# An attention loop with the pixel products half a pair later, and a reordered end of a retention pipeline

## What was changed

In the attention loop, TensorE's pixel and output products of a pair are taken one body later, and the projection two; the second image's scores are split in two pieces, and the lists of ScalarE and VectorE are reordered to match. At the end of the retention, GpSimd's addition of `sb2` goes behind the sum with the gate, VectorE takes two of the four tiles of the last second normalisation, and the softmax is taken in two parts (24 tiles, then 8), with the searched copy of the probabilities written before the stored one. Each hunk's changed lines, with one line around them:

```diff
 MID = T // 2
+PARTS = ((0, TG * (NG - 2)), (TG * (NG - 2), NP))
...
 sp.wait_ge(h_copied, NP)
-sp.wait_ge(hn_ready, NG)
-sp.wait_ge(pr_ready, 1)
+sp.wait_ge(hn_ready, NG + 1)
+sp.wait_ge(pr_ready, 4)
 sp.dma_start(prob_rows.rearrange("(i p) c -> p i c", p=T2), rows[:, :, :]).then_inc(table_out, 16)
...
     r = rstd[(g + 1) % 2][:, LN2]
-    for u in range(TG):
+    for u in range(TG if g < NG - 1 else TG // 2):
         ins = nc.gpsimd.tensor_scalar(rows[:, TG * g + u, 0:D], h_all[:, TG * g + u, :], r[:, u:u + 1], nmr[(g + 1) % 2][:, 1, u:u + 1],
...
     ins.then_inc(hn_ready, 1)
-    pool.wait_ge(hn_ready, g + 1)
+def add_sb2(g):
+    pool.wait_ge(hn_ready, g + 1 if g < NG - 1 else NG + 1)
     hg = h_all[:, TG * g:TG * g + TG, :]
...
         sum_gate(i - 1)
+    if i >= 2:
+        add_sb2(i - 2)
...
-def body(i, first=False, last=False):
-    exps(2 * i + 1, 1, range(0, 2))
+def body(j, first=False, second=False, last=False):
     if not first:
-        relu(2 * i - 1)
-    exps(2 * i + 1, 1, range(2, 3))
+        copy_px(2 * j - 2, 0)
+        exps(2 * j, 0)
+    exps(2 * j + 1, 1, range(0, 1))
+    if not first:
+        relu(2 * j - 2, second)
+    exps(2 * j + 1, 1, range(1, 2))
+    if not first:
+        copy_px(2 * j - 1, 1)
     if not last:
-        copy_q(i + 1)
-    exps(2 * i + 1, 1, range(3, CH))
-    copy_px(2 * i, 0)
+        copy_q(j + 1)
+    exps(2 * j + 1, 1, range(2, 4))
     if not last:
-        copy_g_mid(i + 1)
-        exps(2 * i + 2, 0, range(0, 1))
-    relu(2 * i, first)
-    if not last:
-        exps(2 * i + 2, 0, range(1, 2))
-    copy_px(2 * i + 1, 1)
-    if not last:
-        exps(2 * i + 2, 0, range(2, CH))
+        copy_g_mid(j + 1)
+    if not first:
+        relu(2 * j - 1)
+    exps(2 * j + 1, 1, range(4, CH))
...
 body(0, first=True)
-with act.Fori(1, NP - 1) as i:
-    body(i)
+body(1, second=True)
+with act.Fori(2, NP - 1) as j:
+    body(j)
 body(NP - 1, last=True)
-relu(2 * NP - 1)
+for b in range(2):
+    copy_px(2 * NP - 2 + b, b)
+    relu(2 * NP - 2 + b)
...
     nc.scalar.copy(logit[:, TG * g:TG * g + TG, :], bank[2][0:T2, 0:TG * E].rearrange("p (u e) -> p u e", u=TG)).then_inc(lg_done, 1)
+def exp_logits(r):
+    act.wait_ge(lx_ready, r + 1)
+    lo, hi = PARTS[r]
+    nc.scalar.activation(logit[:, lo:hi, :], logit[:, lo:hi, :], ACT.Exp).then_inc(le_ready, 1)
...
         silu(i - 1)
+    if i == NG:
+        exp_logits(0)
     if ahead:
...
-act.wait_ge(lx_ready, 1)
-nc.scalar.activation(logit[:], logit[:], ACT.Exp).then_inc(le_ready, 1)
+exp_logits(1)
...
-def body(i, p, first=False, last=False):
-    add_bias(2 * i + 1, 1, first=first, chunks=range(0, 2))
-    row_sums(2 * i, 0, 1)
-    turn_probs(2 * i, 0, 0, first=first)
-    add_bias(2 * i + 1, 1, chunks=range(2, 4))
-    row_sums(2 * i, 0, 2)
-    turn_probs(2 * i, 0, 1)
-    add_bias(2 * i + 1, 1, chunks=range(4, 5))
+def body(j, p, first=False, last=False):
+    add_bias(2 * j + 1, 1, first=first, chunks=range(0, 1))
+    row_sums(2 * j, 0, 1)
+    add_bias(2 * j + 1, 1, chunks=range(1, 3))
+    row_sums(2 * j, 0, 2)
+    turn_probs(2 * j, 0, 0, first=first)
+    add_bias(2 * j + 1, 1, chunks=range(3, 4))
+    turn_probs(2 * j, 0, 1)
+    row_sums(2 * j + 1, 1, 0)
     if not first:
-        hard_swish(2 * i - 1, 1 - p, 1)
-    row_sums(2 * i + 1, 1, 0)
-    turn_probs(2 * i, 0, 2)
-    row_sums(2 * i + 1, 1, 1)
-    row_sums(2 * i + 1, 1, 2)
+        hard_swish(2 * j - 2, 1 - p, 0)
+    add_bias(2 * j + 1, 1, chunks=range(4, CH))
+    turn_probs(2 * j, 0, 2)
+    turn_probs(2 * j + 1, 1, 0, first=first)
     if not last:
-        copy_g(i + 1, 0)
-        copy_g(i + 1, 2)
+        copy_g(j + 1, 0)
+        copy_g(j + 1, 2)
     if not first:
-        take_h(i - 1)
-    for t in range(3):
-        turn_probs(2 * i + 1, 1, t, first=first)
+        hard_swish(2 * j - 1, 1 - p, 1)
+    row_sums(2 * j + 1, 1, 1)
     if not last:
-        add_bias(2 * i + 2, 0)
-    hard_swish(2 * i, p, 0)
+        add_bias(2 * j + 2, 0)
+    row_sums(2 * j + 1, 1, 2)
+    turn_probs(2 * j + 1, 1, 1)
     if not last:
-        row_sums(2 * i + 2, 0, 0)
+        row_sums(2 * j + 2, 0, 0)
+    if not first:
+        take_h(j - 1)
+    turn_probs(2 * j + 1, 1, 2)
...
 body(NP - 1, 1, last=True)
-hard_swish(2 * NP - 1, 1, 1)
+for b in range(2):
+    hard_swish(2 * NP - 2 + b, 1, b)
 dve.wait_ge(px_copied, 2 * NP)
...
     dve.wait_ge(h2_done, g + 1)
+n_steps = 0
+m = [n_steps]
+def then(ins):
+    m[0] += 1
+    ins.then_inc(step, 1)
+    dve.wait_ge(step, m[0])
+def less_max(r):
+    lo, hi = PARTS[r]
+    dve.wait_ge(lg_done, hi // TG)
+    then(nc.vector.tensor_reduce(lmax[:, lo:hi], logit[:, lo:hi, :], AX.X, ALU.max))
+    nc.vector.tensor_tensor(logit[:, lo:hi, :], logit[:, lo:hi, :], lmax[:, lo:hi].unsqueeze(2).to_broadcast([T2, hi - lo, E]),
+                            ALU.subtract).then_inc(lx_ready, 1)
+def probabilities(r):
+    lo, hi = PARTS[r]
+    n = hi - lo
+    dve.wait_ge(le_ready, r + 1)
+    then(nc.vector.tensor_reduce(lsum[:, lo:hi], logit[:, lo:hi, :], AX.X, ALU.add))
+    then(nc.vector.reciprocal(lsum[:, lo:hi], lsum[:, lo:hi]))
+    nc.vector.tensor_tensor(prob_j[:].rearrange("p j (c e) -> p c j e", e=E)[:, lo // TG:hi // TG],
+                            logit[:, lo:hi, :].rearrange("p (c j) e -> p c j e", j=TG),
+                            lsum[:, lo:hi].rearrange("p (c j) -> p c j", j=TG).unsqueeze(3).to_broadcast([T2, n // TG, TG, E]),
+                            ALU.mult).then_inc(pr_ready, 1)
+    nc.vector.tensor_tensor(rows[:, lo:hi, D:ROW], logit[:, lo:hi, :], lsum[:, lo:hi].unsqueeze(2).to_broadcast([T2, n, E]),
+                            ALU.mult).then_inc(pr_ready, 1)
+def second_norm_half():
+    g = NG - 1
+    dve.wait_ge(rstd_ready, NG + 3)
+    r = rstd[NG % 2][:, LN2]
+    for u in range(TG // 2, TG):
+        ins = nc.vector.tensor_scalar(rows[:, TG * g + u, 0:D], h_all[:, TG * g + u, :], r[:, u:u + 1], nmr[NG % 2][:, 1, u:u + 1],
+                                      ALU.mult, ALU.add)
+    ins.then_inc(hn_ready, 1)
...
         moments(i + 2, mean_var1)
+    if i == NG:
+        less_max(0)
     if i >= 1:
...
     root(i)
-n_steps = 0
-m = [n_steps]
-def then(ins):
-    m[0] += 1
-    ins.then_inc(step, 1)
-    dve.wait_ge(step, m[0])
-dve.wait_ge(lg_done, NG)
-then(nc.vector.tensor_reduce(lmax[:], logit[:], AX.X, ALU.max))
-nc.vector.tensor_tensor(logit[:], logit[:], lmax[:].unsqueeze(2).to_broadcast([T2, NP, E]), ALU.subtract).then_inc(lx_ready, 1)
-dve.wait_ge(le_ready, 1)
-then(nc.vector.tensor_reduce(lsum[:], logit[:], AX.X, ALU.add))
-then(nc.vector.reciprocal(lsum[:], lsum[:]))
-nc.vector.tensor_tensor(rows[:, :, D:ROW], logit[:], lsum[:].unsqueeze(2).to_broadcast([T2, NP, E]), ALU.mult).then_inc(pr_ready, 1)
-dve.wait_ge(pr_ready, 1)
-nc.vector.tensor_copy(prob_j[:].rearrange("p j (c e) -> p c j e", e=E),
-                      rows[:, :, D:ROW].rearrange("p (c j) e -> p c j e", j=TG)).then_inc(pr_ready, 1)
+second_norm_half()
+probabilities(0)
+less_max(1)
+probabilities(1)
 then(nc.vector.memset(thr[:], 0.0))
...
-def q_product(i, p, first=False, second=False):
+def q_product(i, p, first=False):
...
-def body(i, p, first=False, last=False):
-    s_product(2 * i + 1, 1, p)
+def body(j, p, first=False, second=False, last=False):
     if not first:
-        pe.wait_ge(a_ready, 2 * i - 1)
-        o_product(2 * i - 1, 1)
+        px_product(2 * j - 2, 0, 1 - p, j - 1, first=second)
+        s_product(2 * j, 0, p, j)
+    if not first and not second:
+        project(j - 2, p)
+    s_product(2 * j + 1, 1, p, chunks=range(0, 4))
+    if not first:
+        if not second:
+            pe.wait_ge(h_copied, j - 1)
+        o_product(2 * j - 2, 0)
+        px_product(2 * j - 1, 1, 1 - p, j - 1)
     if not last:
-        q_product(i + 1, 1 - p)
-    px_product(2 * i, 0, p, i, first=first)
+        q_product(j + 1, 1 - p)
+    s_product(2 * j + 1, 1, p, chunks=range(4, CH))
+    if not first:
+        pe.wait_ge(a_ready, 2 * j - 1)
+        o_product(2 * j - 1, 1)
     if not last:
-        g_product(i + 1)
-    if not first:
-        project(i - 1, 1 - p)
-    if not last:
-        s_product(2 * i + 2, 0, 1 - p, i + 1)
-    if not first:
-        pe.wait_ge(h_copied, i)
-    o_product(2 * i, 0)
-    px_product(2 * i + 1, 1, p, i)
+        g_product(j + 1)
...
 body(0, 0, first=True)
-body(1, 1)
+body(1, 1, second=True)
 with pe.Fori(1, NP // 2 - 1) as j:
...
 body(NP - 1, 1, last=True)
+px_product(2 * NP - 2, 0, 1, NP - 1)
+project(NP - 2, 0)
+pe.wait_ge(h_copied, NP - 1)
+o_product(2 * NP - 2, 0)
+px_product(2 * NP - 1, 1, 1, NP - 1)
 pe.wait_ge(a_ready, 2 * NP - 1)
...
 def turn_hn(g):
-    pe.wait_ge(hn_ready, g + 1)
+    pe.wait_ge(hn_ready, g + 1 if g < NG - 1 else NG + 1)
     if g + 2 < NG:
...
 shared_hidden(0, 3)
-pe.wait_ge(pr_ready, 2)
+pe.wait_ge(pr_ready, 3)
 for j in range(TG):
```

## The computation

```python
# 1. attention of 49 query points over 196 pixels, 64 images, 12 heads
kv = linear_bn(x, kv_w, ...).reshape(64, 196, 12, 32 + 64)      # k, v
q = linear_bn(xs, q_w, ...).reshape(64, 49, 12, 32)             # xs: every second row and column of x
attn = softmax(einsum('bqhd,bkhd->bhqk', q, k) * scale + bias)
out = hard_swish(einsum('bhqk,bkhd->bqhd', attn, v))
h = linear_bn(out, proj_w, ...)                                 # 64 x 49 tokens of 128

# 2. retention, with a residual
l = layernorm(h)
ret = einsum((einsum(l @ W_Q, l @ W_K) / 4) * decay, l @ W_V)   # 8 heads of 16
h = h + silu(l @ W_G + group_norm(ret)) @ W_O

# 3. experts that choose their tokens, with a residual
n = layernorm(h)
probs = softmax(n @ gate_w)                                     # 3136 tokens x 16 experts
scores, idx = top_k(probs.T, 196)
routed = scatter_add(idx, expert_mlp(n[idx]) * scores)
return h + routed + gelu(n @ sw1 + sb1) @ sw2 + sb2
```

## Baseline

| what | value |
|---|---|
| time, median of 3 runs | 817.86 us (816.3 to 820.21) |
| the profiled execution: its time, its span | 818.68 us, 816.9 us |
| TensorE matmul (PE) busy | 673.8 us, 82% |
| VectorE (DVE) busy | 444.7 us, 54% |
| ScalarE (ACT) busy | 363.2 us, 44% |
| GpSimd (POOL) busy | 264.2 us, 32% |
| chain of waits that ended last, by engine | PE 55%, DVE 21%, issue 8%, POOL 6%, DMA 4%, ACT 3% |

### Its profile

How to read it: one execution, slowest core, us unless ns; L and a number is a source line. 1 busy time by engine, 2 the same in 40 slices (tenths; PEclk the granted TensorE clock), 3 DMA queues, 4 the chain that set the end, 5 groups by cost and what they waited for, 6 DMA issues and landing times.

```text
span 816.9 us, 28306 instructions
## 1 busy us (share of the span) xinstructions
PE 673.8 (82%) x10694; PEld 585.5 (72%) x10694; DVE 444.7 (54%) x1867; ACT 363.2 (44%) x1103; POOL 264.2 (32%) x457
## 2 busy tenths in 40 slices
PE   4989898989899898989898957899957997767671
PEld 4878787878888888888888844666745776656661
DVE  6566666665656565656565742665535788311110
ACT  1264546464646465555555525655413332132230
POOL 2042323232333323232323210213131110677774
PEclk9999999999999999999999979798856999698986
DMA  8821313131323222222222100000002510255531
GB/s 205 179 69 46 88 43 87 43 87 43 80 50 78 52 72 58 70 59 64 66 61 69 36 1 2 2 3 3 2 2 62 160 31 11 72 118 117 142 65 17
DMA packets 38480, 51.38 MB, mean 63 GB/s; under 512 B 12800, under 2 KB 28591, under 8 KB 38429
## 3 DMA queue, kind: packets, MB, share of 16 engines
q1 hardware_dynamic: 33308, 47.24, 23.0%
q0 software_dynamic: 5120, 3.42, 3.0%
HBM read 45.61 MB, written 5.02 MB: 62 GB/s over the span
## 4 chain that ended last, share of the span: by engine, by line
PE 55%; DVE 21%; issue 8%; POOL 6%; DMA 4%; ACT 3%; DVEq 1%; SPq 1%; POOLq 0%; ACTq 0%
PE psum L1120 17%; PE psum L1105 10%; PE psum L1127 6%; DVE probs L733 5%; DVE p_t L746 3%; PE psum L1135 3%; POOL out_dram L436 3%; PE psum L1091 3%; PE psum L1338 2%; DMA idx_b<-in_idx_dram 2%; DVE a_t L769 1%; PE psum L1470 1%; PE psum L1280 1%; POOL tok L428 1%; PE psum L1304 1%
## 5 line engine op out<-in xcount | busy, mean ns | idle before, releaser
L380 POOL TENSOR_SCALAR probs<-probs,p_rec 128x196 f32<-128x196 f32 (+1 forms) x320 | 132.3, 428 | 317.4 <-DVE p_rec L760 317.4
L464 ACT ACTIVATE probs<-probs,neg_max 128x196 f32<-128x196 f32 (+1 forms) x320 | 143.3, 451 | 100.0 <-DVE neg_max L733 100.0
L1120 PE MATMUL psum<-p_t,x_b 32*97 32x160 f32 (+1 forms) x3584 | 140.9, 300 | 48.5 <-DVE p_t L746 48.5
L1120 PEld LDWEIGHTS psum<-p_t,x_b 32*97 32x97 f32 x3584 | 123.9, 161 | 55.2 <-DVE p_t L746 32.0
L733 DVE CUSTOM_DVE_ANT_0 probs<-psum,bias_neg 128x196 f32<-128x196 f32 (+1 forms) x320 | 97.0, 345 | 59.6 <-PE psum L1105 58.9
L1105 PE MATMUL psum<-x_t,g_t 97*128 97x196 f32 (+1 forms) x640 | 122.6, 340 | 0.7 <-DVE g_t L752 0.7
L1105 PEld LDWEIGHTS psum<-x_t,g_t 97*128 97x128 f32 (+1 forms) x640 | 102.9, 185 | 8.3 <-issue 6.1
L746 DVE STREAM_TRANSPOSE p_t<-probs 128x448 f32<-128x448 f32 (+1 forms) x192 | 99.1, 542 | 0.9
L482 ACT COPY px_t<-psum 97x640 f32<-97x640 f32 x64 | 44.3, 692 | 104.9 <-PE psum L1120 104.9
L752 DVE COPY g_t<-psum 97x392 f32<-97x392 f32 x64 | 33.2, 561 | 80.6 <-PE psum L1091 80.6
L1135 PEld LDWEIGHTS psum<-px_t,v_aug 97*64 97x64 f32 x1536 | 50.0, 137 | 18.8 <-issue 18.2
(11 more groups left out here) (207 smaller groups left out, 1016.3 us busy)
## 6 DMA issues: line engine op xcount, KB each, us to landing
x_b<-in_x_b_dram SPq DMA_DIRECT2D x128, 169.8 KB, 3.3
w<-in_w_dram SPq DMA_DIRECT2D x32, 256.0 KB
x_t<-in_x_t_dram SPq DMA_DIRECT2D x32, 147.0 KB, 2.7
idx_b<-in_idx_dram SPq DMA_DIRECT2D x7, 525.2 KB
prob_rows<-rows SPq DMA_DIRECT2D x1, 1764.0 KB
out_dram<-out_g SPq DMA_DIRECT2D x8, 196.0 KB
x_s<-in_x_s_dram SPq DMA_DIRECT2D x32, 36.8 KB, 3.1
b<-in_b_dram SPq DMA_DIRECT2D x16, 49.0 KB
```

What stands on the lines that cost most here:

```text
L380: ins = nc.gpsimd.tensor_scalar(probs[0:m, kp, c, 0:N], probs[0:m, kp, c, 0:N], p_rec[0:m, kp, c:c + 1], 0.0, ALU.mult, ALU.add)
L464: nc.scalar.activation(probs[0:m, kp, c, 0:N], probs[0:m, kp, c, 0:N], ACT.Exp, bias=neg_max[0:m, kp, c:c + 1], scale=-1.0, accum_out=p_su ...
L1120: ins = nc.tensor.matmul(px_bank[r][0:CA, 0:n * SQ], x_b[p][SQ * r:SQ * (r + 1), b, j, :], p_t[b][SQ * r:SQ * (r + 1), 0:n, j * SQ:(j + 1) ...
```

## Timing with the edit

The kernel now needs 6.8% less time.

The changed kernel takes 763.45 us (median of 4 runs, 760.74 to 767.73) against 817.11 us before (also 4 runs): a ratio of 0.9321, 95% interval 0.9282 to 0.9359, or 54 us less. The prediction was 780 us, with a range of 772 to 796: the right way, and too little. The profiled execution has a span of 761.2 us (before: 816.9). For the experiments the kernel before was run again, 13 times, with a median of 819.87 us; their ratios go by that series. One run of the retention's part (822.35 us, over 1.5% above the fastest of its kernel) counts as disturbed and is left out of its ratio.

A forecast was written before the change was run, and what follows sets the result against it. The prediction took TensorE to bound the attention, and one chain the end of the retention. It summed 818 - 33 (attention waits) - 5 (retention) = 780 us, 8 times in 10 between 772 and 796.

The forecast's parts named there:

- its one wait: Attention, TensorE: a pair's first-image pixel product waits for its transposed probabilities; 29 waits, 37.7 us, 1.40 of a pair's 13.83.
- the copies of g and the transposes: Attention: transposes end about 1 us (first image) and 2 us (second) before their pixel products; copies lie under the moved product.
- The way to the other side: Attention: VectorE reaches the copies of g late, next scores wait, a pair loses 1.8 us; 825 us, chance of slower 0.04.
- the attention's term: Attention loop: 33 of the 37.7 us of recorded TensorE waits taken as won.
- The forecast's own 12.5 us a pair: Attention loop: TensorE runs nearly back to back after the change, at about 12.5 us a pair.
- The deduction: Attention loop: one more split product costs perhaps 0.1 us a pair, so 33 of 37.7 us are taken as won.
- The retention's 5 us: End of the retention, all in one chain: 1.6 + 0.8 + 2.8 = 5 us; search and experts move up with it.
- 1.6 (the addition of `sb2`): End of the retention: the addition leaves the chain in the last step, 1.26 us, and partly in the step before; 1.6 us.
- 0.8 (half of the last normalisation): End of the retention: half of the last normalisation, 1.75 us, goes to another engine; 0.8 us.
- 2.8 (the softmax): Behind the last logits: the softmax shrinks from 4.4 to 1.6 us, its last part being a quarter as wide; 2.8 us.

## Looking back

### Why the forecast of 780 us had the right mechanism and too small a size

**The main cause.** The kernel went from 817 to 763 us, and 49 of these 54 us come from the attention loop: with the attention part of the change alone it took 770.4 us against 819.9. In each pair of images TensorE had stood idle until VectorE had transposed the first image's probabilities, 37.7 us in 29 waits between 60 and 460 us. With the pixel products half a pair later these transposes end before they are needed, no such wait is left, and pairs take 12.20 and 12.31 us in turn in place of 13.83 and 13.66. In the kernel before, the chain of waits left TensorE for 3.8 us of the pair shown, to run through VectorE's bias, transposes and a hard-swish in their fixed order. That this order held TensorE up is shown for 0.44 of the 1.40 us of a wait: with the awaited transpose taken ahead of a hard-swish and a reciprocal, and nothing else changed, the wait fell by 0.44 us, the pair by 0.43, the kernel by 15 us. For the rest of the wait the order is argued from the chain.

**What was right.** That TensorE bounds the attention, that its one wait would go, that the copies of g and the transposes would lie under the moved products, and that no new wait would take its place. The room is smaller than forecast: around 400 us the first image's last transpose ends 0.5 us before its pixel product starts (forecast: 1), the second's 1.3 us (forecast: 2), and the copies of g 0.7 us before the next scores. The way to the other side (VectorE late for the copies of g, 825 us) didn't come up: over the steady pairs TensorE's waits have no row at all.

**The step that failed** is the size of the attention's term. The forecast took the 37.7 us of recorded waits, took off 0.1 us a pair for a score product that is split in two, and entered 33 us as won. Run alone, the attention part gave 49 us (45 to 54), 16 more. Per pair, 33 us over 32 pairs are 1.03 us, and the mean pair became 1.49 us shorter, from 13.75 to 12.26. The forecast's own 12.5 us a pair, set against the mean of 13.75, would have given 1.25 x 32 = 40 us. In the profiles the last projection starts 47.9 us earlier, and four things make up most of the way from 33 to there.

- Waits outside the window. The 37.7 us were read from a 400 us window, which holds 29 of the 32 pairs. Over the whole attention there are 32 such waits of 40.4 us, beside one of 8.1 at its end to which one of 7.1 answers in the changed kernel: 2.7 us more.
- The deduction, 4.7 us. Of it 0.1 x 32 = 3.2 us are the split, and the other 1.5 had no reason given. The split costs nothing: the score products of a pair, each from its start to its successor's, sum to 3.60 us before and 3.61 now, and with the split undone in the changed kernel a pair is 0.13 to 0.19 us longer (766.95 us in all).
- A pair without the wait is shorter than its recorded idle time says. Four pairs with waits from 1.40 down to 0.78 us, two of the kernel before and two of the one with only VectorE's order changed, are 12.43 or 12.44 us plus the wait, so by that line a pair without one would take 12.43; they take 12.20 and 12.31, on average 0.17 less, or some 5 us over 30 pairs. The starts of the products show where the 0.23 of the shorter pair lies. Before, the query product (209.16) ran its 0.92 us to the end and the wait followed; now its successor starts 0.75 us after it (0.17 less). The projection's slot went from 215.63 - 214.24 = 1.39 to 1.32 us (0.07), with another product behind it.
- A dip of the clock. The profile of the kernel before has one pair of 15.50 us, 1.7 us longer than its like: between 182 and 186 us the granted clock was 0.62; in the 6 us ahead of it TensorE had been busy for 4.92 us, at 1.00. The changed kernel's profile has no such pair. Whether the timed runs have it is not shown.

```profile
209.16 0.92 PE L1080 MATMUL psum<-x_s,wq_t 97*96 97x98 f32 x8
...
214.24 1.55 PE L1127 MATMUL psum<-proj,a_t 128*98 128x128 f32 x12
215.63 1.82 PE L1105 MATMUL psum<-x_t,g_t 97*128 97x196 f32 x10
```

The page Perfetto Trace Analysis of the Trainium skill, section Identifying the Most-Contended Engine, says that matmul busy time is a poor measure of how near TensorE is to its limit, as matmuls are pipelined, and points to the share of the peak rate that the matmuls reach and to the weight loads' share instead. The trace agrees: 362 of 400 us busy left 9.4% to win, and the mean pair became 10.8% shorter; the weight loads went from 82% of the stretch to 91%.

**The retention's 5 us** agree with the time: alone, that part gave 3 to 9 us. Its terms were 1.6 (the addition of `sb2`), 0.8 (half of the last normalisation) and 2.8 (the softmax). Between the two profiled executions, the last two ways from the norms to the gated sum's SiLU fell by 0.4 and 0.8 us (4.44 to 4.02, 4.42 to 3.58), that from the last norms to the logits by 1.6 (5.17 to 3.56), and that from the logits to the copied probabilities by 2.5 (5.27 to 2.74). Then 0.8 us were given back (2.99 to 3.78): the first threshold product stands in TensorE's list behind shared products that wait for ScalarE's GELU, and these now come last. That the softmax is no longer what the search waits for was not foreseen. These are the sizes at the clock that each execution had, so that the terms are not confirmed one by one: from the last norms to the logits the granted clock was 0.50 before and 0.75 now.

**What stays open.** How much of the retention's gain is the clock was not tried, and it is not small. From the last logits to the first result of the search, the kernel before, the kernel with the attention part alone (its end is that of before) and the changed kernel have these rows:

```profile
622.98:631.24 8.26, 6.43 (x24) 3.50 (x25) 6.04 (x16) 6.49 (x10) 0.00 (x0) 0.77 0.34 94
```

```profile
575.51:586.10 10.59, 8.85 (x23) 5.43 (x24) 6.05 (x17) 6.24 (x10) 0.00 (x0) 0.50 0.49 132
```

```profile
570.74:577.26 6.52, 4.97 (x24) 3.00 (x25) 4.07 (x17) 4.42 (x9) 0.00 (x0) 1.00 0.45 124
```

The same old end takes 8.26 us at a mean granted clock of 0.77 and 10.59 at 0.50, the lower level (1.2 GHz; 10.58 us, also at 0.50, in the kernel with only VectorE's order changed), so the new end's gain there is 1.7 us or 4.1, and the 0.8 us given back holds only against the first. All three traces with the new end have 1.00 and 6.52 us in it. In the 13 us ahead of it TensorE had been busy alike, at 0.50, in the first two (9.42 of 13.0 us, 9.41 of 13.5), and why the clock rose earlier in one is not known. From the end of the attention to the last logits, kernels with the old end take 130.6 to 132.5 us at a mean granted clock of 0.76 to 0.78, those with the new one 126.0 to 126.3 at 0.80. And 1.7 of the span's 55.7 us lie behind the first result of the search; from its last result to the end, the kernels of this study vary between 143.7 and 146.9 us whatever their end of the retention.

### What to carry to other kernels

Read a wait's worth from the period of the loop, start to start and averaged over its bodies, not from the sum of recorded idle times: here the product ahead of the wait gave 0.17 us more, as its successor now starts before its recorded end, and the mean pair gave 1.49 us where the recorded wait was 1.31. Where an engine works down a fixed list, look at what stands ahead of the awaited instruction: taking a transpose ahead of a hard-swish and a reciprocal gave 15 us, and moving the consumer half a period later gave 49. After a shortened end, ask what the next consumer waits for now, and compare the granted clock of the stretches before a gain is put down to the edit: the same old end took 8.26 and 10.59 us.

### What the runs showed of the hardware that was not expected

Some operations of VectorE that read two tensors were held while GpSimd added two tensors. In the kernel before, the same small operation of the search takes 0.16 us by itself and 0.55 when GpSimd is adding, until that ends (636.45 + 1.27 = 637.72 us; 637.19 + 0.55 = 637.74):

```profile
634.41 0.16 DVE L948 TENSOR_TENSOR cand<-thr,digits 128x4 int32<-128x4 int32 x1
...
636.45 1.27 POOL L415 TENSOR_TENSOR out_g<-out_g,h_all 98x512 f32<-98x512 f32 x1 [15.21 <-ACT out_g L630]
...
637.19 0.55 DVE L948 TENSOR_TENSOR cand<-thr,digits 128x4 int32<-128x4 int32 x1
```

In the changed kernel the moved addition of `sb2` meets the first part of the softmax in the same way. The write of `prob_j` takes 1.29 us beside it, where that of `rows`, of as many elements, takes 0.55 behind it. The layout of `prob_j` is not the reason: for the last 8 tiles, with GpSimd idle, the two writes take 0.29 and 0.28 us. A reciprocal, with one input, takes 0.30 us beside GpSimd, no more than the 0.35 us for a third more elements in the kernel before with GpSimd idle:

```profile
568.55 1.27 POOL L408 TENSOR_TENSOR h_all<-h_all,sb 98x512 f32<-98x512 f32 x1
568.60 0.30 DVE L951 RECIPROCAL lsum<-lsum 98x24 f32<-98x24 f32 x1
568.94 1.29 DVE L952 TENSOR_TENSOR prob_j<-logit,lsum 98x384 f32<-98x384 f32 x1
...
570.15 0.55 DVE L956 TENSOR_TENSOR rows<-logit,lsum 98x384 f32<-98x384 f32 x1
```

It cost nothing here, as both writes ended by 570.70 us and the last logits came at 570.74. The page SBUF — State Buffer of the Trainium skill, section Who interferes with whom, says that a VectorE instruction with two SBUF inputs contends with a GpSimd instruction that reads SBUF, for a read interface that one of them holds for its whole instruction. The trace agrees, with these 0.55 and 1.29 us.

The two bodies of the unrolled loop, of the same instructions on other buffers, differed by a steady 0.18 us in the wait (1.40 and 1.22 before, 0.96 and 0.78 with VectorE's order changed), and by 0.11 us in the changed kernel, which has no wait (12.31 and 12.20). Why was not tried.
